# Single wide PSUM copies in place of eight narrow ones, and a combine that starts two key tiles earlier

### Which function is being tuned?

```python
scores = einsum('bhqd,bhkd->bhqk', rope(q) * scaling, rope(k))   # 32 half-heads of width 32
probs = softmax(scores).reshape(b, 16, 2, s, s)
w = probs[:, :, 0] - lam * probs[:, :, 1]
attn = einsum('bhqk,bhkd->bhqd', w, v)
attn = attn * rsqrt(mean(attn * attn) + EPS) * subln_g * (1 - LAMBDA_INIT)
x = x + attn.reshape(b, s, d) @ Wo
h = layernorm(x)
topk_w, topk_idx = top_k(softmax(h @ gate_w), 2)
e0, e1 = silu(h @ w0.T + b0), silu(h @ w1.T + b1)
x = x + e0 * topk_w[0] * (topk_idx[0] == 0) + e1 * topk_w[1] * (topk_idx[1] == 1)
```

### Which lines change?

Three edits. In `transpose_tile`, the copies of a transposed tile into `hfmb` (eight of 128x128) become one of 128x1024, and the projection waits for that one. In the output stage, the eight ScalarE copies into `h2_all` become one, and the eight VectorE copies into `h2f` become one. In attention, the steps of the combine are placed from key tile 4 on, every second tile, not from key tile 6.

```diff
@@ transpose_tile
+        if CHW == 128 and dst_col == 0:
+            ev = A(lambda sc: sc.copy(dst[:, 0:NCH * 128], trbuf[:, 0:NCH * 128]),
+                   waits=[(s_pe, pe_c[-1])] + list(evac0_waits))
+            return pe_c[-1], [ev] * NCH
         evac_c = []
         for c in range(NCH):
@@ attention
-            if pending and j >= 6 and (j % 2 == 0):
+            if pending and j >= 4 and (j % 2 == 0):
                 pending.pop(0)()
@@ p4_tr
-        aev = None
-        for c in range(NCH):
-            aev = A(lambda sc, c=c, t=t, ab=ab: sc.copy(
-                h2_all[:, t * D + c * 128: t * D + (c + 1) * 128],
-                psTR[ab][:, c * 128:(c + 1) * 128]),
-                waits=[(s_pe, pe_last)] if c == 0 else ())
+        aev = A(lambda sc, t=t, ab=ab: sc.copy(
+            h2_all[:, t * D:(t + 1) * D], psTR[ab][:, :]),
+            waits=[(s_pe, pe_last)])
@@ p4_vev
-        vev = None
-        for c in range(NCH):
-            vev = V(lambda v, c=c, ab=ab: v.tensor_copy(
-                h2f[ab][:, c * 128:(c + 1) * 128],
-                psTR[ab][:, c * 128:(c + 1) * 128]),
+        vev = V(lambda v, ab=ab: v.tensor_copy(h2f[ab][:, :], psTR[ab][:, :]),
                 waits=[(s_pe, p4_pe[t]), (s_act, p4_ae[t]),
-                       (s_pe, last_h2f[ab])] if c == 0 else ())
+                       (s_pe, last_h2f[ab])])
```

### What does the profiler show before the change?

How to read it: one execution, slowest core, us unless ns; L and a number is a source line. 1 busy time by engine, 2 the same in 40 slices (tenths; PEclk the granted TensorE clock), 3 DMA queues, 4 the chain that set the end, 5 groups by cost and what they waited for, 6 DMA issues and landing times.

```text
span 4259.2 us, 48628 instructions; the slowest of 8 cores (4233.5 to 4259.2 us)
## 1 busy us (share of the span) xinstructions
PE 3215.3 (75%) x16100; PEld 931.9 (22%) x16100; DVE 1094.7 (26%) x2159; ACT 2605.2 (61%) x3590; POOL 71.1 (2%) x116
## 2 busy tenths in 40 slices
PE   2636647888888888788888888888888888715598
PEld 1313312221122122222112222122221122103332
DVE  3647735211111111111111111111111111116622
ACT  1424411477777777877777777777777778702211
POOL 0000000000000000000000000000000000000000
PEclk9868879787778787888878888787887779857799
DMA  2234421000000000000000000000000000023201
GB/s 83 77 107 122 116 72 45 15 2 2 2 2 2 3 2 2 3 2 3 2 2 3 2 2 3 2 2 2 3 2 3 2 2 3 2 81 93 67 35 45
DMA packets 96042, 108.20 MB, mean 25 GB/s; under 512 B 57780, under 2 KB 70198, under 8 KB 95800
## 3 DMA queue, kind: packets, MB, share of 16 engines
q1 hardware_dynamic: 88888, 84.11, 6.9%
q0 software_dynamic: 6912, 20.98, 1.7%
HBM read 84.09 MB, written 20.97 MB: 25 GB/s over the span
## 4 chain that ended last, share of the span: by engine, by line
PE 50%; ACT 23%; DMA 15%; issue 8%; DVE 3%; ACTq 1%; SPq 0%; DVEq 0%; POOL 0%; POOLq 0%
ACT pt L700 21%; PE psA L678 13%; PE psS L665 12%; PE psZ L688 8%; PE pp L292 3%; PE psE L1049 3%; DMA xbuf<-x 2%; PE psZ L607 2%; DMA ctab<-cosk 2%; DMA stab<-sink 2%; PE psE L1054 2%; PE psZ L619 2%; DMA xbuf<-xq 1%; PE psXO L855 1%; DMA wst<-wo 1%
## 5 line engine op out<-in xcount | busy, mean ns | idle before, releaser
L700 ACT ACTIVATE pt<-psS,mneg_bc 128x1024 bf16<-128x1024 f32 x2048 | 2210.7, 1113 | 661.8 <-PE psS L670 657.0
L678 PE MATMUL psA<-pt,Vtm 128*64 128x512 bf16 x1984 | 911.2, 459 | 422.7 <-ACT pt L700 386.8
L683 PE MATMUL psA<-pt,Vtm 128*64 128x512 bf16 x1984 | 944.9, 476 | 0.0
L670 PE MATMUL psS<-Qfm,Kfm 32*128 32x512 bf16 x2048 | 914.9, 452 | 0.0
L665 PE MATMUL psS<-Qfm,Kfm 32*128 32x512 bf16 x2048 | 913.6, 451 | 1.2 <-DVE Lmat L561 1.2
L692 PE MATMUL psZ<-pt,ones64b_s 128*64 128x512 bf16 x1984 | 912.3, 460 | 0.0
L688 PE MATMUL psZ<-pt,ones64b_s 128*64 128x512 bf16 x1984 | 910.1, 459 | 0.0
L678 PEld LDWEIGHTS psA<-pt,Vtm 128*64 128x64 bf16 x1984 | 223.9, 113 | 1070.1 <-issue 1070.1
L665 PEld LDWEIGHTS psS<-Qfm,Kfm 32*128 32x128 bf16 x2048 | 185.6, 93 | 1136.8 <-issue 1136.8
L599 DVE RECIPROCAL zrbuf<-psZ 128x512 f32<-128x512 f32 x64 | 214.9, 3358 | 750.5 <-PE psZ L720 750.5
L292 PE MATMUL pp<-wbuf,hfmb 128*128 128x512 bf16 x1280 | 336.5, 423 | 81.7 <-DMA hfmb<-hfm_s 43.0
(11 more groups left out here) (144 smaller groups left out, 2218.8 us busy)
## 6 DMA issues: line engine op xcount, KB each, us to landing
xbuf<-x SPq DMA_DIRECT2D x32, 512.0 KB
xbuf<-xq SPq DMA_DIRECT2D x16, 512.0 KB
hfm_s<-hfmb POOLq DMA_DIRECT2D x32, 256.0 KB, 3.3
hfmb<-hfm_s SPq DMA_DIRECT2D x32, 256.0 KB
xqb<-xq SPq DMA_DIRECT2D x16, 512.0 KB
wst<-w SPq DMA_DIRECT2D x32, 256.0 KB
out<-ybuf POOLq DMA_DIRECT2D x16, 512.0 KB, 2.9
ctab<-cosk SPq DMA_DIRECT2D x32, 128.0 KB
```

The lines of the kernel that those rows point to most:

```text
L670: smm = T(lambda t, p=p, r1=r1, g=g, j=j, qc=qc: t.matmul(psS[:, p * 1024 + 512: p * 1024 + 1024], Kfm[r1:r1 + 32, g * S + j * 128: g * S ...
L678: T(lambda t, jj=jj, pm=pm, d=d, aset=aset: t.matmul(psA[aset][0:64, :], Vtm[:, jj * D + d * 64: jj * D + d * 64 + 64], pt[:, pm * 1024: p ...
L683: T(lambda t, jj=jj, pm=pm, d=d, aset=aset: t.matmul(psA[aset][64:128, :], Vtm[:, jj * D + d * 64: jj * D + d * 64 + 64], pt[:, pm * 1024 ...
L700: A(lambda sc, p=p: sc.activation(pt[:, p * 1024: p * 1024 + 1024], psS[:, p * 1024: p * 1024 + 1024], AF.Exp, bias=mneg_bc[:, 0:1], scale ...
```

### What were the times without the change?

| what | value |
|---|---|
| time, median of 3 | 4262.48 us (4260.29 to 4262.97) |
| profiled execution, time | 4260.78 us |
| its span, slowest core | 4259.2 us |
| PE, ACT, DVE busy | 75%, 61%, 26% |
| attention, 800 to 3710 us | PE 2446 us, ACT 2253 us, DVE 427 us busy |
| Q pass, 60 to 228 us | ACT 69 us, DVE 111 us, PE 90 us busy |
| K pass, 268 to 540 us | ACT 127 us, DVE 206 us, PE 176 us busy |
| output stage, 3790 to 4040 us | ACT 65 us, DVE 141 us, PE 140 us busy |
| first cast of the 16 weight row blocks to the last (L974) | 3814.0 to 4028.8 us |

### Did it help?

New time over old: 0.9825, so faster.

The changed kernel takes 4191.85 us (median; 4187.46 to 4200.67) against 4265.37 us for the kernel before in the same comparison: ratio 0.9825, 95% interval 0.9809 to 0.984, so about 74 us faster.

The account below looks back on a forecast made before the run. It took attention as paced by TensorE and the exponentials, the K pass by loads, the output stage by a serial chain. Only the output stage gained: 4262.5 less 11, about 4251 us, range 4238 to 4264 us.

Parts of the forecast that it names:

- The output stage: Output stage: merging both copy groups on the serial chain saves 0.8 us a tile, 11 us over about 14 tiles.
- The ScalarE copies: Output stage: eight ScalarE copies of 1.46 us become one of 1.11 us, saving about 0.35 us a tile.
- the VectorE copies: Output stage: eight VectorE copies of 1.67 us become one of 1.22 us, saving about 0.45 us a tile.
- The Q and K passes: Projection passes: wide copy gains nothing; three loads end to end pace a K tile at 8.72 us, Q has the same order.
- The attention stage: Attention: placing the combine earlier gains nothing; its VectorE steps already wait 13 us a group for TensorE.

### Why was the prediction wrong?

The main cause of the 74 us: in the kernel before TensorE runs at half clock in the first part of 423 of 504 attention groups, and in these traces the clock comes back inside the stage only behind one f32 matmul of 128 rows, the first of the combine of the group before; the change moved the start of that matmul from 15.7 to 12.8 us after the group's start. Tiles at half clock went from 9.43 to 5.57 of 32, a group from 45.54 to 44.58 us, and 63 such steps make about 60 us. With the earlier combine alone the kernel kept most of the gain: 0.9871 of the time before (interval 0.9814 to 0.9927), with 5.68 slow tiles a group. With the wide copies alone it did not: 0.9992 (0.9961 to 1.0023), 9.00 slow tiles. That the kernel would get faster was forecast, but only the 10 us of the output stage came by the path that the forecast gave.

Point by point:

- The output stage was forecast at 11 us from 16 tiles, and it gave 10 us (347 to 337 us; 14 us with the copies alone, where a tile went from 14.27 to 13.51 us, 0.76 us against the 0.8 us forecast). This term was right. The ScalarE copies fell from 1.46 to 1.01 us a tile (1.11 was forecast) and the VectorE copies from 1.67 to 1.22 us (1.22 was forecast), one behind the other on the chain. The Trainium skill, "VectorE: DVE Perf Modes", section "The TRN2 errata", says for VectorE and ScalarE that a fixed latency is paid once by a large instruction and by each of many small ones; it says so of reads from SBUF; these copies, which read PSUM, also took less time as one than as eight.
- The Q and K passes were forecast at nothing, because the loads of a tile follow one another on one queue. That held: 8.72 us and 8.65 us between x loads, and the last weight cast behind them at 593.6 and 592.4 us, although the copy into `hfmb` itself went from 1.48 to 1.03 us.
- The attention stage was forecast at nothing, and this is the step that failed: "placing it earlier only moves idle time; the loop is paced by TensorE and the exponentials". The first half was read from VectorE's wait for the combine's f32 matmul (13 us a group, now 10.3 us), which indeed costs nothing. The second half was true as well, and it was the hint: when TensorE paces the loop, what sets TensorE's speed is on the path. The attention stage shrank by 68 us (2872 to 2804 us), where the forecast had 0. A place in the instruction stream was priced only by what waits for it, and not by the clock at which its neighbours run. The page before had it: a granted clock of 7 to 8 tenths in the attention slices, and score matmuls of 451 ns on average where a fast one takes 380 ns.

What ties the clock to this matmul is more than one pair of traces. In eight kernels with 504 groups each, every rise of the clock inside a group came at the key tile right behind that matmul (or behind an extra one of the same shape) or within the two after it, wherever it stood: at tiles 11 to 13, at 9 to 11 with the combine two tiles earlier, at 7 to 9 with it four tiles earlier. An extra f32 matmul of constants at key tile 6, with the combine untouched, brought the rise to tiles 6 to 8. The first group of the stage, which has no combine to run, stayed at half clock over all its 32 key tiles on every core of all eight kernels. Nothing else in the group brought the clock back: bf16 matmuls with the same weight shape (128x64) run all through the slow stretch, and so does the combine's second f32 matmul (64 rows, not 128) where it meets one: with the extra matmul in place, 50 groups had fallen to half clock ahead of it and stayed there to the group's end. Nor is the first one certain: in one group of the kernel with the combine four tiles earlier it ran and the clock stayed at 0.50.

The split of the combine shows the rest. Its first three steps alone, moved earlier, gave 22 us (0.9949, interval 0.9923 to 0.9975); its later eight steps alone, moved earlier, lost 48 us (1.0112, 1.0051 to 1.0172); both together gave 55 us. So the two parts do not add up. The place of the first f32 matmul sets where the slow stretch ends, and how the steps lie together sets how often the clock falls a second time late in a group (5.2% of the groups with both moved, 9.7% with the first three, 21.6% with the later eight, 18.7% before); such a fall lasts into the next group.

What stays open: why the clock falls where it does, and what it is in the f32 matmul of 128 rows that brings it back; no run replaced it by a bf16 matmul or by one of other size. Moving the combine four tiles earlier instead of two moved the fall along with the rise (3.1 and 5.5 us after the group's start), kept the slow stretch at 9.0 us, and gained nothing more (0.988, interval 0.9832 to 0.9929).

### What carries over to other kernels?

When TensorE paces a stage, read the stage's granted clock before calling a reordering neutral: look in one period of the loop for where the clock falls and what stands where it comes back, and price a move by that too. A matmul that is small in the sum of the work can set the speed of its neighbours, so after any move of work within a loop compare the durations of one unmoved instruction before and after. Merging small PSUM copies into one paid only where they lie on the chain: 0.76 us a tile in the output stage, of 0.90 us by which the copies got shorter, and nothing that the traces show in the passes that wait for loads.

### What did the runs show of the hardware that was not expected?

- TensorE at half clock can be busy without a gap and stay there: 16.40 us busy of 16.40 us at a granted 0.50 in a group of the kernel before, up to an f32 matmul of 128 rows that took 1.91 us, and 1.00 behind it. An f32 matmul of 64 rows that took 1.97 us at half clock was followed by 0.50. The Trainium skill, "TensorE: Matmul & The Clock Gate", section "What's actually happening", says that the throttled clock is the default and activity releases it; here bf16 matmuls that kept the engine busy by the records (whose ends are modelled) did not release it, and the measurement decides.
- The clock falls soon after a group's start, where TensorE stood still for 1.17 us waiting for an exponential, but not in every group: 70 of 504 groups of the kernel before had no slow tile and took 41.4 us, against 45.54 us on average. The stop alone does not decide it: the groups of the kernel before that did not fall there had the same one (median 1.17 us, as in those that fell). By these groups, as an estimate, a kernel that never fell would take 4.1 us a group less than the kernel before and 3.2 us less than the changed one.
- In the profiled execution of the changed kernel the V pass, which the change does not touch, took 199 to 201 us on the four cores of one die and 180 us on the other four. These are its stretches on one core of each kind (the second is the fast one), with granted clocks of 0.85 and 0.99:

```profile
590.00:795.00 205.00, 161.71 (x596) 55.26 (x594) 106.08 (x287) 34.74 (x66) 0.00 (x0) 0.85 0.17 39
```

```profile
600.00:790.00 190.00, 145.12 (x609) 53.52 (x607) 106.25 (x288) 34.76 (x66) 0.00 (x0) 0.99 0.19 44
```

On those four cores the record of the granted clock has a third value there, 0.81 (for instance from 640 to 730 us on core 0), which no core has in any other of the eight profiled executions; they have it in the Q and K passes and in the output stage too, and not in attention. This is the +8 us of the first row of the stage table; in every other profiled execution all cores had 179 to 180 us in the V pass.
